# A causal-attention and mixture-of-experts kernel: the last expert's rows in a DRAM buffer of their own, and chunk 2's places counted ahead of chunk 3's normalised rows

## The diff under test

1. The result rows of expert 7, the last, go to a new DRAM tensor `picked_last` of 2,048 rows, also filled with zeros at the start. The two halves of `picked` are loaded when experts 0 to 6 have been scattered, and added to the residual; then `picked_last` is loaded to a buffer of its own on chip and added, and the chunks are stored. A token is sent to expert 7 at most once, so its row in `picked_last` is the token's number.
2. In the last rounds of `between` chunk 2's second choice moves from h = 3 to h = 1 and its places, with TensorE's count, from h = 5 to h = 3, which is ahead of chunk 3's `normalise` and its transposes at h = 4.
3. ScalarE runs one Gelu on a column of a small buffer before it waits for the experts' first rows, so that its table is loaded there.

```diff
--- before.py
+++ after.py
@@ -76,6 +76,9 @@
         picked = nc.dram_tensor("picked_dram", (2 * S, D), F32, kind="Internal").ap()
 
 
+        picked_last = nc.dram_tensor("picked_last_dram", (S, D), F32, kind="Internal").ap()
+
+
         ps = ctx.enter_context(nc.psum_tensor("ps", [P, 8, 512], F32))
 
 
@@ -152,6 +155,7 @@
         rest = shared[:, 6 * CW:8 * CW].rearrange("p (k s) -> p k s", k=2)
         oT = shared[:, 0:2 * CW].rearrange("p (b s) -> p b s", b=2)
         attn = shared[:, 2 * CW:6 * CW].rearrange("p (t d) -> p t d", t=TILES)
+        gath_last = shared[:, 4 * CW:8 * CW].rearrange("p (t d) -> p t d", t=TILES)
         taug = shared[0:DM + 1, 6 * CW:7 * CW]
         qk = shared[:, 4 * CW:8 * CW].rearrange("p (b g s) -> p b g s", b=2, g=2)
         gsgn = rest[:, 0, :].rearrange("p (g d) -> p g d", g=4)
@@ -293,7 +297,10 @@
         e2_mm = sem("e2_mm")
         eo_ready = sem("eo_ready")
         eo_sent = [sem(f"eo_sent{i}") for i in range(2)]
+        last_sent = sem("last_sent")
         picked_loaded = [sem(f"picked_loaded{i}") for i in range(CH)]
+        last_loaded = [sem(f"last_loaded{i}") for i in range(CH)]
+        two_added = sem("two_added")
         out_ready = sem("out_ready")
         out_stored = sem("out_stored")
 
@@ -558,7 +565,7 @@
             load(eb1c[:, :, :], eb1, w2_loaded)
 
             sp.wait_ge(consts, 1)
-            for dst in (slot_in, picked):
+            for dst in (slot_in, picked, picked_last):
                 n = dst.shape[0] // P
                 load(dst.rearrange("(t p) d -> p t d", p=P),
                      zeros[:, 0:dst.shape[1]].unsqueeze(1).to_broadcast([P, n, dst.shape[1]]), zero_filled)
@@ -579,13 +586,18 @@
                 load(slotrows[:, e, 0:ET - 1, :], src[0:P * (ET - 1), :].rearrange("(t p) d -> p t d", p=P),
                      slots_loaded[e])
                 load(slotrows[0:LAST, e, ET - 1, :], src[P * (ET - 1):CAP, :], slots_loaded[e])
-            for n, s in enumerate(eo_sent):
-                sp.wait_ge(s, 16 * ET * E // 2)
+
+            sp.wait_ge(eo_sent[0], 16 * ET * E // 2)
+            sp.wait_ge(eo_sent[1], 16 * ET * (E // 2 - 1))
             for t in range(CH):
                 for k in range(2):
                     load(gath[:, k, CT * t:CT * t + CT, :],
                          picked[S * k + CW * t:S * k + CW * t + CW, :].rearrange("(t p) d -> p t d", p=P),
                          picked_loaded[t])
+            sp.wait_ge(last_sent, 16 * ET)
+            for t in range(CH):
+                load(gath_last[:, CT * t:CT * t + CT, :],
+                     picked_last[CW * t:CW * t + CW, :].rearrange("(t p) d -> p t d", p=P), last_loaded[t])
             for t in range(CH):
                 sp.wait_ge(out_ready, t + 1)
                 load(out[0].rearrange("(t p) d -> p t d", p=P)[:, CT * t:CT * t + CT, :],
@@ -707,7 +719,7 @@
 
                 pool.wait_ge(slots_ready, t + 1)
                 if t == 0:
-                    pool.wait_ge(zero_filled, 16 * 2)
+                    pool.wait_ge(zero_filled, 16 * 3)
                 for i in range(CT * t, CT * t + CT):
                     for k in range(2):
                         pool.indirect_dma_start(
@@ -732,10 +744,11 @@
                 for n in range(ET):
                     pool.wait_ge(eo_ready, ET * e + n + 1)
                     m = min(P, CAP - P * n)
+                    where, rows = (picked, 2 * S) if e < E - 1 else (picked_last, S)
                     pool.indirect_dma_start(
-                        picked[:, :], bass.IndirectOffsetOnAxis(ap=to_row[0:m, e, n:n + 1], axis=0),
-                        eo[0:m, e % 2, n, :], None, bounds_check=2 * S - 1, oob_is_err=False)\
-                        .then_inc(eo_sent[e % 2], 16)
+                        where[:, :], bass.IndirectOffsetOnAxis(ap=to_row[0:m, e, n:n + 1], axis=0),
+                        eo[0:m, e % 2, n, :], None, bounds_check=rows - 1, oob_is_err=False)\
+                        .then_inc(eo_sent[e % 2] if e < E - 1 else last_sent, 16)
 
 
         @block.scalar
@@ -924,6 +937,9 @@
                             copy_queries(t + 1)
                         exp_feature(n + 2)
                     between(t, h)
+
+
+            link(act.activation(cexp[:, 0:1], cexp[:, 1:2], ACT.Gelu))
 
             def modulate_slots(e):
                 act.wait_ge(xs_turned, e + 1)
@@ -1305,13 +1321,13 @@
                     choose_first(t - 2)
                 if h == 2 and 1 <= t <= CH:
                     residual(t - 1)
-                if h == 3 and t >= 2:
+                if t >= 2 and h == (1 if t == CH else 3):
                     choose_second(t - 2)
                 if h == 4 and 1 <= t <= CH:
                     normalise(4 * CH + t - 1, t - 1, x_row(t - 1), nrm_row(t - 1), nrm_ready)
                 if h == 5 and t < CH:
                     divide(t, 0)
-                if h == 5 and t >= 2:
+                if t >= 2 and h == (3 if t == CH else 5):
                     slots(t - 2)
                 if h == 7 and 1 <= t <= CH:
                     shift_logits(t - 1)
@@ -1337,7 +1353,8 @@
             link(dve.tensor_tensor(smeta[:, 2, :, :], first, w_a, ALU.mult))
             link(dve.tensor_tensor(smeta[:, 3, :, :], second, w_b, ALU.mult))
             link(dve.tensor_tensor(smeta[:, 2, :, :], smeta[:, 2, :, :], smeta[:, 3, :, :], ALU.add))
-            link(dve.tensor_scalar(second, second, float(S), -1.0, ALU.mult, ALU.add))
+            dve.tensor_scalar(second[:, 0:E - 1, :], second[:, 0:E - 1, :], float(S), -1.0, ALU.mult, ALU.add)
+            link(dve.tensor_scalar(second[:, E - 1:E, :], second[:, E - 1:E, :], 0.0, -1.0, ALU.mult, ALU.add))
             link(dve.tensor_tensor(second, second, number, ALU.add))
 
             link(dve.tensor_scalar(smeta[:, 4, :, :], number, 0.0, float(2 * S), ALU.is_equal, ALU.mult))
@@ -1364,7 +1381,13 @@
                 xc = X[:, at, :]
                 gc = gath[:, 0, at, :]
                 link(dve.tensor_tensor(gc, gc, gath[:, 1, at, :], ALU.add))
-                dve.tensor_tensor(xc, xc, gc, ALU.add).then_inc(out_ready, 1)
+                dve.tensor_tensor(xc, xc, gc, ALU.add).then_inc(two_added, 1)
+            dve.wait_ge(two_added, CH)
+            for t in range(CH):
+                dve.wait_ge(last_loaded[t], 16)
+                at = slice(CT * t, CT * t + CT)
+                xc = X[:, at, :]
+                dve.tensor_tensor(xc, xc, gath_last[:, at, :], ALU.add).then_inc(out_ready, 1)
 
 
         @block.tensor
```

## The computation

```python
def _L1_ffn_ref(x, router_w, router_b, w1, b1, w2, b2):
    capacity = max(1, math.ceil(N / E * CAPACITY_FACTOR))   # N 2048, E 8, factor 1.25: 320
    x_flat = x.reshape(N, D)
    gates = jax.nn.softmax(x_flat.astype(jnp.float32) @ router_w + router_b, axis=-1)
    _, topk_idx = jax.lax.top_k(gates, TOP_K)               # TOP_K 2
    expert_mask = jax.nn.one_hot(topk_idx, E, dtype=jnp.int32).sum(1)
    pos = jnp.cumsum(expert_mask, axis=0) - 1
    expert_mask = expert_mask * (pos < capacity)
    valid = expert_mask > 0
    ...
    h = jax.nn.gelu(jnp.einsum('ecd,edh->ech', buf, w1) + b1[:, None, :], approximate=False)
    out = jnp.einsum('ech,ehd->ecd', h, w2) + b2[:, None, :]
    gathered = out[e_idx, pos_g]
    weights = (gates * valid).astype(x.dtype)
    y = jnp.einsum('ned,ne->nd', gathered, weights)
    return y.reshape(B, T, D)

x = x + gb * _L1_ffn_ref(h, ...)
```

## Where the time went without the edit

| | us |
|---|---|
| median of the runs before the change | 764.12 (763.19 to 764.22) |
| the profiled execution, its time | 764.04 |
| the profiled execution, its span | 762.3 |
| the last chunk's residual in layer 1 | 661.64 |
| scatters of chunks 2 and 3 into `slot_in` begin | 669.95 |
| last of them issued | 689.15 |
| first metadata operation on VectorE (its wait is for the slot loads) | 702.43 |
| TensorE's matmuls of the last expert end | about 743.2 |
| last scatter into `picked` issued | 746.16 |
| loads of `picked` begin | 748.38 |

### Its profile

One profiled execution on the slowest core, in us unless ns is written; L12 is line 12 of the kernel. 1 busy time (PEld: TensorE's weight loads), 2 busy tenths in 40 slices (PEclk: granted clock), 3 DMA queues, 4 the chain that ended last, 5 costly groups with the idle time before them and its releaser, 6 DMA issues.

```text
span 762.3 us, 17172 instructions
## 1 busy us (share of the span) xinstructions
PE 639.6 (84%) x6872; PEld 288.2 (38%) x6872; DVE 560.3 (74%) x1346; ACT 453.4 (59%) x875; POOL 154.7 (20%) x204
## 2 busy tenths in 40 slices
PE   4768999999999999999999999599867898515990
PEld 2532222333333333333332333345634555413780
DVE  6788999899888998888977661648786688631333
ACT  1612565778778777777788898233267787203430
POOL 7711010101011120011110112301121004461551
PEclk9965999999999999999999999889789999556995
DMA  4556900000610004200000000600000001003016
GB/s 131 141 154 114 214 8 1 3 1 1 110 17 2 1 1 86 40 2 1 1 2 1 2 2 2 248 1 1 0 3 3 3 3 32 20 20 73 26 32 175
DMA packets 32532, 31.99 MB, mean 42 GB/s; under 512 B 5124, under 2 KB 28812, under 8 KB 32196
## 3 DMA queue, kind: packets, MB, share of 16 engines
q1 hardware_dynamic: 29836, 27.77, 14.8%
q0 software_dynamic: 1792, 2.54, 1.1%
q10 hardware_dynamic: 824, 0.59, 0.3%
HBM read 20.64 MB, written 11.12 MB: 42 GB/s over the span
## 4 chain that ended last, share of the span: by engine, by line
PE 54%; DVE 24%; ACT 10%; SPq 5%; issue 4%; DMA 2%; POOL 2%; POOLq 0%; DVEq 0%; ACTq 0%
PE ps L1373 51%; DVE tmax L1063 12%; SPq L480 5%; ACT pT L817 4%; DVE KS L1199 3%; POOL slot_in_dram L713 1%; ACT QS L794 1%; ACT KS L897 1%; PE ps L1477 1%; ACT KS L896 1%; DVE stats L958 1%; DVE nrm L972 1%; PE ps L1470 1%; DMA KS<-picked_dram 1%; DVE mv L963 1%
## 5 line engine op out<-in xcount | busy, mean ns | idle before, releaser
L1063 DVE TENSOR_REDUCE tmax<-ps 128x1 f32<-128x512 f32 (+3 forms) x640 | 346.8, 604 | 47.5 <-PE ps L1373 43.5
L817 ACT ACTIVATE pT<-ps 128x512 f32<-128x512 f32 (+3 forms) x640 | 289.7, 547 | 103.3 <-PE ps L1373 101.5
L1373 PE MATMUL ps<-QS,KS 64*128 64x512 bf16 (+3 forms) x1280 | 161.7, 350 | 4.6 <-DVE tmax L1063 2.4
L1373 PE MATMUL ps<-pT,Vg 128*32 128x512 f32 (+3 forms) x1280 | 151.3, 546 | 2.5 <-ACT shared L802 2.0
L1373 PE MATMUL ps<-KS,QS 64*128 64x512 bf16 (+3 forms) x640 | 136.7, 366 | 14.1 <-DVE tmax L1063 6.2
L691 POOL TENSOR_SCALAR_AFFINE_SELECT pT<-pT 128x512 f32<-128x512 f32 x64 | 40.6, 635 | 373.4 <-ACT pT L817 373.3
L1373 PEld LDWEIGHTS ps<-KS,QS 64*128 64x128 bf16 x640 | 40.4, 95 | 156.7 <-DVE tmax L1063 110.8
L1373 PEld LDWEIGHTS ps<-QS,KS 64*128 64x128 bf16 x1280 | 56.3, 95 | 67.8 <-ACT pT L817 20.7
L621 POOL TENSOR_TENSOR rstd<-ve,neghalf 128x4 f32<-128x4 f32 x20 | 20.5, 1023 | 133.5 <-DVE ve L967 133.5
L1199 DVE SCALAR_TENSOR_TENSOR KS<-ps,KS 128x1024 f32<-128x1024 f32 x32 | 39.0, 1218 | 8.8 <-ACT KS L897 8.7
L896 ACT ACTIVATE KS<-ps 128x1024 f32<-128x1024 f32 x32 | 32.7, 1021 | 17.8 <-PE ps L1373 17.5
(11 more groups left out here) (205 smaller groups left out, 651.8 us busy)
## 6 DMA issues: line engine op xcount, KB each, us to landing
QS<-in_L_ffn_w_dram SPq DMA_DIRECT2D x2, 2048.0 KB, 10.4
qk_parts_dram<-shared SPq DMA_DIRECT2D x24, 128.0 KB, 2.5
KS<-qk_parts_dram SPq DMA_DIRECT2D x12, 192.0 KB
picked_dram<-zeros SPq DMA_DIRECT2D x1, 2048.0 KB, 19.4
KS<-picked_dram SPq DMA_DIRECT2D x8, 256.0 KB, 4.9
slot_in_dram<-zeros SPq DMA_DIRECT2D x1, 1320.0 KB, 14.1
QS<-qk_parts_dram SPq DMA_DIRECT2D x20, 64.0 KB
QS<-qk_parts_dram SPq DMA_DIRECT2D x6, 192.0 KB
```

The source lines that it names most:

```text
L817: act.activation(pT[:, u % 3, j, off:CW], ps[:, ring_bank(('score', n)), off:CW], ACT.Exp, scale=SCALE)\
L1063: dve.tensor_reduce(tmax[:, it % 2, HG * qi + 2 * pr + o, kc:kc + 1], ps[:, ring_bank(('piece', 2 * a + o)), 0:piece_width(a)], AX.X, ALU. ...
L1373: return pe.matmul(o, lhsT, rhs, start=start, stop=stop, skip_group_check=True)
```

## Timing with the edit

Run time stayed within half a per cent, down by 0.34%.

| | before | changed |
|---|---|---|
| median, us | 763.63 (762.84 to 764.33, 8 runs) | 761.38 (759.83 to 761.98, 8 runs) |
| ratio to before | | 0.9966, 95% interval 0.9956 to 0.9975 |
| profiled execution, time / span | 764.04 / 762.3 | 761.4 / 759.7 |
| last scatter into `slot_in` issued | 689.15 | 686.36 |
| first metadata operation | 702.43 | 699.48 |

A forecast was written before the change was run, and what follows sets the result against it. Where the change acts, GpSimd's scatters and then DMA were taken to bound the kernel; the TensorE-bound experts only shift. 764.1 - 2.9 (scatters) - 0.8 (tail) = 760.4 us, range 758.4 to 762.4.

The forecast's parts named there:

- The scatter stage: GpSimd's scatters before the experts: first starts at 666.2 instead of 669.95, ninth near 677.3 instead of 680.21; 2.9 us gained.
- the second limit: Ninth scatter: chunk 3's places, there at 676.49, come about 0.15 later, though eight scatters end at 676.4.
- The table load: Before the first expert: moving it forward gains nothing, as rows wait for metadata, held up by slot loads until 702.43.
- The tail: After the experts: eight loads start 3.8 us sooner, then 1 MB more and one addition instead of two; 0.8 us gained.
- the 0.2 us for sharing the engines and for the later stores: Tail: expert 7's scatters share DMA engines with the loads and overlapped stores come later; gain taken as 0.8 us.
- The danger named in the forecast: Tail: expert 7's scatters behind all eight loads, last rows 6 us later, about 766 us; chance of slower 0.05.

## Looking back

### Why the gain was there, and smaller than forecast

**The main cause.** The forecast was 3.7 us, from 764.1 to 760.4: 2.9 by earlier scatters and 0.8 in the tail. The kernel's median is 761.38 us, and it is 2.6 us faster (0.9966, interval 0.9956 to 0.9975), because chunk 2's places are ready earlier; nothing else in the change has a gain that the runs show. GpSimd's chain of scatters into the experts' slots begins at 666.24 instead of 669.95, its last is issued at 686.36 instead of 689.15, and the slot loads, the experts and the last scatter of result rows (743.48 instead of 746.16) all move with it. With this part alone the kernel took 760.76 us, ratio 0.9954 (0.9937 to 0.9971); with the last expert's buffer alone it took 764.05, ratio 1.0001 (0.9988 to 1.0014).

**The scatter stage: forecast 2.9 us, came 2.8.** The forecast put the first scatter at 666.2 and the ninth at 677.3; they came at 666.24 and 677.43. It held because it looked at the second limit as well: chunk 2's eight scatters moved by 3.7 us, but the ninth needs chunk 3's places, and these could not come sooner (676.65 instead of 676.49). So 0.9 us of the 3.7 turned into idle time of GpSimd.

**The table load: forecast nothing, brought nothing.** With the load at 694.39, after the first slot loads had been issued at 688.35, and with it at 671.28, well before them, the way from the issue of the slot loads to the last scatter of result rows took 54.96 us both times. The first expert's result rows wait on VectorE for the metadata, which began at 699.59 and 699.48, when the slot loads were there.

**The tail: forecast 0.8 us, came -0.1.** This step failed. The forecast took the tail as a sum: the eight loads 3.8 us sooner, then 1 MB more in about 3.5 us, then one addition (0.69) instead of two. That leaves about 1.0 us, and some 0.2 of it was given up for expert 7's scatters on the same DMA engines and for stores that come later. The start was as forecast: against the experts' last scatter the loads began 3.84 us sooner. Behind it, counted from their issue, the changed kernel has 10.17 us until the last pair can be added (9.75 before), 4.02 us of additions (1.42 before) and 3.65 us of stores behind the last addition (2.75 before). The sum of the three differences is 0.42 + 2.60 + 0.90 = 3.92 us, which takes the 3.84 back.

The middle one came close to the forecast: 3.5 + 0.69 = 4.19 us behind the eight loads were counted, and 4.02 were measured. In part that is luck, because the forecast named one path there and two end together. The last rows landed at about 755.3, 3.3 us after the last pair, with one addition behind them, as forecast; but VectorE's four additions, all in program order behind the last pair, take as long by themselves. The term that was mis-sized is the 0.2 us for sharing the engines and for the later stores: it came to 0.42 + 0.90 = 1.32 us, most of it stores. The last addition did end 0.82 us sooner against the experts' last scatter (12.57 us after it, 13.39 before). But before, the stores of the first chunks ran under the loads, and now all four wait behind the last pair, and the 0.90 us that they take longer is more than what was won.

**Which of the two ways back sets the end.** The 1 MB that is read in addition is the smaller half. With the reads left out and the additions kept, the tail went from 16.22 to 16.01 us, and the DMA engines stood idle for 4.3 us while VectorE added. With the additions left out and the reads kept it went to 14.73 us, with the DMA engines busy to the end. With both left out it went to 12.36 us, and the kernel to 757.21 us. So VectorE's four additions, and the stores that wait for them, set the end of the changed kernel. The read is only just hidden under them: with it the fourth addition starts 0.66 us behind the third, and without it 0.60. Without the additions, reads and stores together keep the DMA engines busy, and that is the next limit, 1.5 us behind. That the two overlap is why neither alone gives the 3.9 us back.

**The length of the four additions** is what their form costs: 684 to 693 ns each, and 2.57 us for the four, as each starts 0.60 to 0.66 us after the one before. By the Trainium skill, "VectorE: DVE Perf Modes", in the section on the TRN2 errata, an fp32 addition of two tensors with N elements a partition takes (N+151)/0.96 ns; at N = 512 that is 691 ns, and the trace agrees.

**The danger named in the forecast did not come.** It was that expert 7's scatters would stand behind all eight loads. The three took 3.6 us at the median to land, where such scatters took 2.2 before, and SyncE waited 0.4 us for them. The Trainium skill, "DMA: Bandwidth & Descriptors", in the section on queues, rings and completion order, says that a DMA engine goes round between the queues it has work for, packet by packet; a delay of 1.4 us where the whole of the loads took 10 agrees with that.

**What stays open.** The kernel with the places alone had a median 0.6 us below that of the whole change (760.76 against 761.38). Their intervals overlap (0.9937 to 0.9971, 0.9956 to 0.9975) and the tails differ by 0.13 us, so it isn't shown that the buffer costs anything. Holding the eight loads back until expert 7's rows had landed cost 2.4 us by the ratios (0.9997 against 0.9966) and 3.66 us by the tails of the traces; the spread of those runs, 2.9 us, is as large as what would have to be told apart. The tails are from one trace of each kernel. And no run loads and adds the last expert's rows chunk by chunk, each right behind its pair, so it isn't shown whether that would bring the stores' 0.9 us back.

### What to carry to other kernels

When part of the work is taken out from behind a late event and done ahead of it, write down for each engine what still stands behind the event, in that engine's own order: here four additions and four stores, 3.5 us, took the place of 3.8 us of loads. A last step done chunk by chunk hides its stores under its loads; split into two passes over all chunks it lets none go until the second (here the first store was issued 12.3 us after the first load instead of 5.5). And where two resources are both near the end, taking one away shows little (0.2 or 1.5 us): leave out both to see what the early start is worth (3.9 us), then put them back one at a time.

### What the runs showed of the hardware

Eight loads of 256 KB, in rows of 512 bytes, took from first issue to the last pair's addition 9.57 to 10.18 us in all the kernels profiled, whether stores, 1 MB more of loads or expert 7's scatters ran beside them; the rate in the four such stretches that were read (before, changed, last rows not read, last rows not added) was 267 to 295 GB/s. The stretch in which only loads and stores of this kind ran to the end moved 290 to 304 GB/s.

GpSimd's first scatter after a wait starts later than one that follows another. After VectorE's last write of the places (676.65) the ninth scatter began at 677.43, 0.78 us later, and the first at 666.24 after 665.39, 0.85 us later, against 0.30 us between two scatters. So the chain, broken once by a wait, paid about 0.5 us more at the ninth scatter than without the break.
